# State-space layer and mixture of experts: 25 early blocks run among the last two pairs' routing

**Profile.** One profiled execution on the slowest core, in us unless ns is written; L12 is line 12 of the kernel. 1 busy time (PEld: TensorE's weight loads), 2 busy tenths in 40 slices (PEclk: granted clock), 3 DMA queues, 4 the chain that ended last, 5 costly groups with the idle time before them and its releaser, 6 DMA issues.

```text
span 330.3 us, 10872 instructions
## 1 busy us (share of the span) xinstructions
PE 284.6 (86%) x2945; PEld 254.2 (77%) x2946; DVE 204.3 (62%) x896; ACT 210.5 (64%) x728; POOL 139.8 (42%) x144
## 2 busy tenths in 40 slices
PE   2999999999999873115999999999999999997591
PEld 2976787887887752104999999999999999996481
DVE  2149688988988965663455656556656566752172
ACT  1674666666666522202788888888888888986064
POOL 1100004575575575760255545545454655444000
PEclk9979999999999987555899999999999999999687
DMA  6999900111111111111122222222222222200784
GB/s 229 277 339 349 444 12 18 55 56 45 46 56 44 46 55 44 53 61 46 43 74 72 67 83 61 67 80 67 66 81 67 71 72 64 49 14 9 250 293 93
DMA packets 25250, 33.18 MB, mean 100 GB/s; under 512 B 4299, under 2 KB 18020, under 8 KB 24832
## 3 DMA queue, kind: packets, MB, share of 16 engines
q1 hardware_dynamic: 20432, 23.29, 23.2%
q0 software_dynamic: 4352, 8.79, 7.8%
q10 hardware_dynamic: 432, 0.67, 0.7%
HBM read 21.76 MB, written 11.50 MB: 101 GB/s over the span
## 4 chain that ended last, share of the span: by engine, by line
PE 76%; DVE 7%; DMA 5%; issue 4%; ACT 3%; POOL 2%; SPq 1%; POOLq 0%; ACTq 0%; DVEq 0%
PE bank L707 18%; PE bank L729 18%; PE bank L702 4%; PE bank L526 4%; PE bank L503 4%; PE bank L512 3%; PE bank L755 3%; PE bank L691 3%; PE bank L719 3%; PE bank L551 2%; PE bank L564 2%; POOL xrows L1502 2%; PE bank L603 2%; PE bank L487 2%; PE bank L574 2%
## 5 line engine op out<-in xcount | busy, mean ns | idle before, releaser
L1518 POOL DMA_INDIRECT yrows<-shared,idi x72 | 74.7, 1037 | 83.1 <-ACT shared L1459 64.2
L1502 POOL DMA_INDIRECT xrows<-rows_all,sli x64 | 62.5, 977 | 75.8 <-DVE sli L1016 58.7
L1438 ACT ACTIVATE shared<-bank,shared 128x128 f32<-128x128 f32 x256 | 73.2, 369 | 20.7 <-PE bank L707 20.7
L707 PE MATMUL bank<-shared 128*128 128x128 f32 x512 | 69.3, 280 | 0.0
L729 PE MATMUL bank<-w2s,shared 128*128 x512 | 68.5, 277 | 0.0
L707 PEld LDWEIGHTS bank<-shared 128*128 128x128 f32 x512 | 63.9, 196 | 0.0
L729 PEld LDWEIGHTS bank<-w2s,shared 128*128 128x128 f32 x512 | 63.2, 194 | 0.0
L1204 DVE COPY shared<-w1s 128x644 f32 x64 | 32.9, 515 | 31.8 <-issue 31.1
L1423 ACT ACTIVATE shared<-bank 128x128 f32<-128x128 f32 x72 | 21.1, 293 | 17.2 <-PE bank L691 17.2
L1459 ACT ACTIVATE shared<-shared,idg 128x128 f32<-128x128 f32 x72 | 30.0, 419 | 1.4 <-DVE shared L1215 1.4
L691 PE MATMUL bank<-cst,shared 128*128 128x128 f32 x72 | 20.4, 284 | 8.2 <-DMA shared<-xrows 8.2
(11 more groups left out here) (195 smaller groups left out, 478.2 us busy)
## 6 DMA issues: line engine op xcount, KB each, us to landing
shared<-xrows SPq DMA_DIRECT2D x64, 70.0 KB
w1s<-in_w1T SPq DMA_DIRECT2D x1, 4128.0 KB, 25.3
w2s<-in_w2T SPq DMA_DIRECT2D x1, 4096.0 KB, 23.0
w1s<-yrows SPq DMA_DIRECT2D x8, 512.0 KB, 7.7
yrows<-shared,idi POOLq DMA_INDIRECT x72
xrows<-zrow SPq DMA_DIRECT2D x1, 1120.0 KB, 14.3
xp_all<-in_xp SPq DMA_DIRECT2D x1, 1024.0 KB, 7.7
w1s<-in_b SPq DMA_DIRECT2D x1, 1024.0 KB, 21.8
```

The costliest lines, as they stand in the source:

```text
L707: m = mm(bank[1 + u][:, f * P:(f + 1) * P], w[:, f * P:(f + 1) * P], xbT[u][:, :], start=True, stop=True)
L1438: m = act(hT[u][:, f * P:(f + 1) * P], bank[1 + u][:, f * P:(f + 1) * P], ACT.Gelu, bias=w[:, F + f:F + f + 1])
L1502: po.indirect_dma_start(out=xrows, out_offset=bass.IndirectOffsetOnAxis(ap=sli[:, g, k:k + 1], axis=0), in_=rows_all[:, g, :], in_offset=N ...
L1518: po.indirect_dma_start(out=yrows, out_offset=bass.IndirectOffsetOnAxis(ap=idi[r][:, 0:1], axis=0), in_=yw[r][:, :], in_offset=None, bound ...
```

**Starting point.**

| | before |
|---|---|
| median of 3 runs | 331.65 us (331.46 to 333.32) |
| profiled execution: time, span | 332.15 us, 330.3 us |
| PE / DVE / ACT / POOL busy | 284.6 / 204.3 / 210.5 / 139.8 us |
| mean granted TensorE clock | 0.926 of full speed |
| stage one, gap, expert blocks (start to end, about) | 0 to 123, 123 to 153, 153 to 310 us |

**Task.**

```python
# per chunk of the state-space layer
scores = einsum('bcihn,bcjhn->bcijh', Cc, Bc) * Lm * dtc
y = y_intra + y_cross + xp * D_param
y = (y / rms * norm_w * silu(z)) @ W_out.T
x = layernorm(x + y)
# experts
logits = -sum((x[:, :, None, :] - keys) ** 2, -1) + x @ rw.T + rb
topv, topi = top_k(logits, 4);  w = softmax(topv)
hidden = gelu(einsum('bld,efd->blef', x, w1) + b1)      # erf form
exp_out = einsum('blef,edf->bled', hidden, w2) + b2
fused = sum(w * take_along_axis(exp_out, topi), axis=2)
return layernorm(x + fused)
```

**Change tried.**

`NE` = 25 is the least number of full blocks that ten tiles' routing can give for any choice of experts. In iteration s = 7 the counts of pairs 0 to 4 go through thirteen VectorE steps to an early table of 25 blocks (expert and first row). The loop of stage one ends after s = 7. What is left of pairs 6 and 7 (scores, norm, router, slots, sends) is then written out on each engine among the steps of blocks 0 to 24. GpSimd's last 16 sends alternate with stores of results. The second table, of 39 full and 8 mixed blocks, is made from all counts less what the early blocks took, in pieces between the VectorE steps of blocks 10 to 17. SyncE fetches the first 25 blocks' rows after the early table is made and the 40 sends of those pairs have landed; before block 25 it waits for the second table and the other 24 sends. Pair 7's reciprocal root of the variance moves from ScalarE (logarithm and exponential) to a power on GpSimd. The steps of stage two use other PSUM banks (7; 3 and 4; 2 and 0), and `shared` is laid out so that the buffers of the two stages that live together do not overlap. The repeated loop of stage two begins at block 32 in place of 8.

```diff
+EARLY = 5
+NE = (EARLY * 2 * P * TOPK - E * (P - 1)) // P + 1
+NBF = NF - NE
...
+        def turned_rows():
+            return bank[7][:, 0:P]
+
+        def hidden_bank(u):
+            return bank[3 + u]
+
+        def out_bank(u):
+            return (bank[2], bank[0])[u][:, 0:D]
+
+        early_cnt, early_tab = bank[6][:, 320:320 + E], bank[1][:, 320:320 + 2 * NE]
 
...
             sp.wait_ge(tab_done, 1)
+            sp.wait_ge(s1["yi_mm"], NT - 2)
             for k in range(TOPK):
-                sp.wait_ge(sent[k], 16 * NT)
+                sp.wait_ge(sent[k], 16 * 2 * EARLY)
 
             def rows_in(s):
                 b = s
                 if not b.live(NBLK):
                     return
+                if b.peeled and b.off == NE:
+                    sp.wait_ge(tab_done, 2)
+                    for k in range(TOPK):
+                        sp.wait_ge(sent2[k], 16 * (NT - 2 * EARLY))
...
+            def early_counts():
+
+                pe.wait_ge(s1["acc_dve"], EARLY)
+                pe.wait_ge(s1["pl_dve"], EARLY)
+                mm(early_cnt, ones16[:, :], acc[EARLY % 2][:, :], start=True, stop=True).then_inc(cnt0_mm, 1)
+
+            def early_blocks():
+
+                pe.wait_ge(c1, 13)
+                pe.wait_ge(s1["pl_dve"], EARLY + 1)
+                mm(early_tab.rearrange("p (k b) -> p k b", k=2), ones[:, :], dg[:, 0:2, 0:NE], start=True, stop=True
+                   ).then_inc(tb0_mm, 1)
+
+            def counts():
+                pe.wait_ge(s1["acc_dve"], NP)
+                pe.wait_ge(s1["ys_dve"], NP)
+                mm(bank[5][:, 0:E], ones16[:, :], acc[NP % 2][:, :], start=True, stop=True).then_inc(cnt_mm, 1)
+
+            def blocks():
+                pe.wait_ge(c2, LINKS_DG)
+                mm(bank[5][:, 64:64 + 4 * NBP], ones[:, :], dg[:].rearrange("p k b -> p (k b)"),
+                   start=True, stop=True).then_inc(tb_mm, 1)
+
...
-            for s in range(1, NP + 4):
+            for s in range(1, NP):
...
+                if s == EARLY + 2:
+                    early_counts()
...
+            def moe(b):
+                step3(Step(0, 4, b, True))
+
+            scores(15)
+            y_cross(14)
+            y_cross(15)
+            y_intra(14)
+            y_transpose(6)
+            early_blocks()
+            out_product(6)
+            y_intra(15)
+            y_back(14)
+            x2_transpose(6)
+            y_back(15)
+            router(6)
             pe.wait_ge(tab_done, 1)
+            skip_products(7)
             pe.wait_ge(ld["w1"], 16)
             pe.wait_ge(ld["w2"], 16)
+            pe.wait_ge(s1["sum_dve"], NT * NC - 1)
             rows_transpose(Step(0, 4, 0, True))
-
-            run_steps(pe, step3, NF - 1, 4, LO3, N3)
+            positions(6)
+            pe.wait_ge(s1["sm0_dve"], NT)
+            pe.wait_ge(s1["sm1_dve"], NT)
+            moe(0)
+            pe.wait_ge(s1["cb_act"], NT)
+            pe.wait_ge(s1["bd_act"], NT)
+            moe(1)
+            y_transpose(7)
+            moe(2)
+            out_product(7)
+            for b in range(3, 7):
+                moe(b)
+            x2_transpose(7)
+            moe(7)
+            router(7)
+            moe(8)
+            moe(9)
+            positions(7)
+            counts()
+            for b in range(10, 16):
+                moe(b)
+            blocks()
+            for b in range(16, NE):
+                moe(b)
+            pe.wait_ge(tab_done, 2)
+
+            run_steps(pe, step3, NF - 1, 4, LO3, N3, first=NE)
...
+            def early_units():
+                ve.wait_ge(cnt0_mm, 1)
+                ve.tensor_copy(cnti[:], early_cnt).then_inc(c1, 1)
+
+            def early_shift():
+                ve.wait_ge(c1, 1)
+                ts_(nbi[:, 0, :], cnti[:], 7, None, ALU.arith_shift_right).then_inc(c1, 1)
+
+            def early_float():
+                ve.wait_ge(c1, 2)
+                ve.tensor_copy(nbf[:, 0, :], nbi[:, 0, :]).then_inc(c1, 1)
+
+            def early_scan():
+                ve.wait_ge(c1, 3)
+                ve.tensor_tensor_scan(cum[:], ones[:, 0:E], nbf[:, 0, :], 0.0, ALU.mult, ALU.add).then_inc(c1, 1)
+
+            def early_cut():
+                ve.wait_ge(c1, 4)
+                ts_(fulls[:, 1:E + 1], cum[:], float(NE), None, ALU.min).then_inc(c1, 1)
+
...
+            def early_table():
+                ve.wait_ge(tb0_mm, 1)
+                ve.tensor_copy(tb[:, 0, 0:NE], early_tab[:, 0:NE])
+                ve.tensor_copy(tbi[:, :, 0:NE], early_tab.rearrange("p (k b) -> p k b", k=2)).then_inc(tab_done, 1)
+
+            def last_var():
+
+                ve.wait_ge(s1["mv_dve"], NP)
+                ve.wait_ge(s1["rv_act"], NP - 1)
+                ts_(lnv[(NP - 1) % 2][:], mv[(NP - 1) % 2][:, :, 1], sm("eps")[:, 1:2], None, ALU.add).then_inc(var_dve, 1)
+
...
+            def units():
...
+            def halves():
...
+            causal0(15)
+            causal1(15)
+            residual(6)
+            res_stats(6)
+            res_moments(6)
+            early_table()
             ve.wait_ge(ld["w1"], 16)
             ve.wait_ge(ld["b2"], 16)
+            ve.wait_ge(s1["yi_mm"], NT - 2)
+            ve.wait_ge(tab_done, 1)
+            normed(6)
             take_w1(Step(0, 4, 0, True))
-
-            run_steps(ve, step3, NF - 1, 4, LO3, N3)
+            square_sums(6)
+            count_chosen(5)
+            logits(6)
+            best(6)
+            best_ids(6)
+            below_best(6)
+            one_hot(6)
+            pack_ids(6)
+            chosen(6)
+            y_scale(7)
+            y_add(7)
+            gates(6)
+            place(6)
+            slots(6)
+            gated(7)
+            moe(0)
+            moe(1)
+            count_chosen(6)
+            moe(2)
+            moe(3)
+            residual(7)
+            res_stats(7)
+            res_moments(7)
+            last_var()
+            moe(4)
+            moe(5)
+            normed(7)
+            square_sums(7)
+            for b in range(6, 9):
+                moe(b)
+            logits(7)
+            best(7)
+            best_ids(7)
+            below_best(7)
+            one_hot(7)
+            chosen(7)
+            moe(9)
+            count_chosen(7)
+            pack_ids(7)
+            moe(10)
+            place(7)
+            slots(7)
+            gates(7)
+            units()
+            moe(11)
+            shifts_of()
+            floats()
+            scans()
+            cuts()
+            moe(12)
+            owned()
+            behind()
+            experts()
+            firsts()
+            moe(13)
+            picks()
+            picked()
+            lows()
+            ends()
+            moe(14)
+            starts()
+            diagonals()
+            moe(15)
+            moe(16)
+            table()
+            rows_of()
+            row_table()
+            moe(17)
+            valid()
+            penalties()
+            halves()
+            for b in range(18, NE - 1):
+                moe(b)
+            ve.wait_ge(tab_done, 2)
+
+            run_steps(ve, step3, NF - 1, 4, LO3, N3, first=NE - 1)
...
+            log_ms(6)
+            inv_rms(6)
+            yT_copy(6)
+            yiT_copy(14)
+            log_var(6)
+            inv_dev(6)
+            yiT_copy(15)
+            x2_copy(6)
+            gate_exp(6)
+            square(7)
+            log_ms(7)
+            inv_rms(7)
+            act(warm[:], ones[:, 0:1], ACT.Gelu)
             bt_copy(Step(0, 4, 0, True))
-            run_steps(ac, step3, NF - 1, 4, LO3, N3)
+            moe(0)
+            moe(1)
+            yT_copy(7)
+            for b in range(2, 7):
+                moe(b)
+            x2_copy(7)
+            moe(7)
+            moe(8)
+            gate_exp(7)
+            run_steps(ac, step3, NF - 1, 4, LO3, N3, first=9)
...
+            def send_one(m_, i):
+                g, k = 2 * m_ + i // TOPK, i % TOPK
+                po.indirect_dma_start(out=xrows, out_offset=bass.IndirectOffsetOnAxis(ap=sli[:, g, k:k + 1], axis=0),
+                                      in_=rows_all[:, g, :], in_offset=None).then_inc((sent if m_ < EARLY else sent2)[k], 16)
+
+            def send(m_):
+                ready(m_)
+                for i in range(2 * TOPK):
+                    send_one(m_, i)
 
...
+            def last_root():
+                po.wait_ge(var_dve, 1)
+                po.tensor_tensor(rv[(NP - 1) % 2][:], lnv[(NP - 1) % 2][:], c("mhalf").broadcast_to([P, NC]), ALU.pow
+                                 ).then_inc(rv_pool, 1)
+
+            def moe(b):
+                give(Step(0, 4, b, True))
+
+            ready(6)
+            for i in range(4):
+                send_one(6, i)
+            moe(0)
+            send_one(6, 4)
+            send_one(6, 5)
+            moe(1)
+            last_root()
+            send_one(6, 6)
+            moe(2)
+            send_one(6, 7)
+            for b in range(3, 7):
```

(177 more changed lines are left out.)

92 lines of the change are left out of this document (41 added, 51 removed).

**Estimate beforehand.** Both long stages were taken as TensorE-bound, with the change acting on the stretch between them. 25 us of earlier start less 3 and 5 us gives 17 us gained, 331.65 to 314.6, say 315 us, range 307 to 322.

**Effect.** Change in run time: -4.5%.

The changed kernel takes 317.54 us (median of 10 runs, 315.55 to 318.52) against 331.95 us for the kernel before beside it: 14.4 us less, a ratio of 0.9546 (95% interval 0.952 to 0.9573). The profiled execution took 315.99 us, with a span of 314.2 us. It is among the quicker ones of this kernel, so times within profiles and medians can differ by 1 to 2 us.

What follows compares the result with a forecast made beforehand.

Steps and rivals of the forecast that it cites:

- Block 0 at about 127 us, 25 us earlier: Between the long stages: block 0 can start once the skip products are issued, near 127 us, 25 us earlier.
- The early table costs 2.5 us in iteration 7: VectorE in iteration 7: thirteen small dependent steps for the early table, put at 2.5 us.
- 3 us of TensorE work between blocks: TensorE among the early blocks: pair 7's products and the second table give back about 3 us.
- 5 us of VectorE and GpSimd delay, overlapping: Early blocks: VectorE's extra work and GpSimd's sends and stores cause overlapping delays, charged together at 5 us.
- the ScalarE loads: ScalarE among the Gelus: one exponential may cost a table load or two, with no time given.
- VectorE has 16 us of extra work in 10 us of slack: VectorE in 25 blocks: about 16 us of routing and table work goes where 10 us of slack is left.
- The half clock at the start of the blocks stays: TensorE at the first blocks: the half clock stays about as it was; no time given.
- The other side, blocks at over 3 us each until 335 us: First 25 blocks: VectorE's in-order queue makes each over 3 us, costing 28 us, ending near 335 us; slower 0.03.

**Why the prediction was right, and where its terms were off.**

I forecast 315 us, range 307 to 322, from 25 us of earlier start less 3 us of TensorE work and 5 us of delays. It is 317.54 us. **The main cause of the gain is that the blocks start 23.6 us earlier (first expert product at 129.7 instead of 153.3 us), and 8.2 us of that are given back over the 25 early blocks.** With the same two tables but all block steps put behind the routing again, the kernel took 326.77 us. So of the 14.4 us, 9.2 come from the overlap itself and about 5.2 to 5.6 (2.7 to 6.6 by the interval) from something that I hadn't separated: with an early table the first rows are fetched before the last sends have landed, and the 7.70 us between table product and first transposition vanish.

The mechanism held, and in the profiles the sum is 23.6 less 2.1 of TensorE work less 6.1 of delay, 15.4 us where I had 17. That what is given back came out at 8.2 us against my 8 is in part luck: the work was smaller than I said, the delay larger, and a shorter half clock at the first blocks hid some of it.

Point by point:

- *Block 0 at about 127 us, 25 us earlier.* I meant the first transposition, 152.16 us before. It ran at 123.98 us, 28.2 us earlier, but its product didn't follow: that came 23.6 us earlier, 1.4 us less than forecast. The copy of the transposed rows stands in ScalarE's queue behind pair 7's squares, logarithm and exponential and the Gelu table, and ran at 129.05 us. ScalarE itself waited for VectorE until 126.34 us and then worked for 2.7 us, 1.28 us of it the table load; before, that load was at 135.19 us, where nothing waited for it. TensorE stood 3.66 us. I had looked at VectorE's and GpSimd's queues and not at ScalarE's. This is read from the traces; no run moved these steps.
- *The early table costs 2.5 us in iteration 7.* It cost 1.5 us. The transposition of pair 6's gated tiles is 2.6 us later than before (115.16 and 117.76 us), but 1.1 us of that is there before the table's first step: VectorE's first gating step is already 1.1 us later (40.17 and 41.26 us), and the last one before the table still is (102.21 and 103.30 us). From there to the next gating step it is 12.28 us before and 13.80 us after. Where the 1.1 us come from stays open; in the six variants of the changed kernel they are 0.5 to 1.5 us. By the last product of stage one only 0.2 us were left (123.22 and 123.45 us), since two groups of products that had stood behind that transposition now run ahead of it, TensorE idles 1.8 instead of 2.4 us on the way, and the last product and those just ahead of it run at full clock (0.69 instead of 1.22 us).
- *3 us of TensorE work between blocks.* 2.1 us in the trace, the sum of the busy pieces of pair 7's two transpositions and two products, the positions, the counts and the table (0.54 us).
- *5 us of VectorE and GpSimd delay, overlapping.* With the ScalarE loads, which I had named and not priced, 6.1 us (8.2 less 2.1) over all 25 blocks, and 7.3 us from block 3 on, where the half clock plays no part. By the steps that took longer than 1.9 us, TensorE's own work taken off, it is 1.6 us at block 7 (VectorE waits for the root on GpSimd), 0.8 at block 10 (the counts wait for VectorE), 1.2 at block 11 (the table loads), 2.6 at blocks 14, 15, 18 and 19 (the weight copy stands behind the second table's steps) and 0.8 at block 22 (a store). So 5 of the 7.3 us reach TensorE through VectorE's queue. No one cause holds them all, though. Moving one root up in GpSimd's queue removed a 2.7 us wait on VectorE and won 0.9 us at block 25, as waits for stores grew from 1.8 to 3.4 us. Leaving out the exponential removed two table loads and won nothing in time. All of it with two stores put ahead of the sends brought 3.4 us, 314.18 us.
- *VectorE has 16 us of extra work in 10 us of slack.* Right in kind, too high in size. VectorE is busy for 39.0 of the 57 us between 130 and 187 us, about 11.5 us more than 25 blocks at 1.10 us need, and it pauses some 0.36 us ahead of each weight copy. At blocks 7, 14, 15, 18 and 19 that copy ends 0.1 us before TensorE begins. With the copy cut from 644 to 8 columns (on top of those three edits) the time fell by only 1.1 us and VectorE waited 5.2 us for stores; yet the short copies of blocks 12 to 15 were still the last thing to end before TensorE. So the number of small steps counts there, more than the columns copied. How the rest divides between VectorE and GpSimd's pace stays open.
- *The half clock at the start of the blocks stays.* In part. The first groups of eight products took 1.92, 1.91 and 1.87 us before (1.2 GHz, a mean granted clock of 0.51 of full over these 5.5 us), and 1.93, 1.53 and 1.10 us after; at full clock, as in later blocks, they take 1.06 us. Blocks 0 to 3 took 7.4 us before and 6.9 us after, 0.7 us of it pair 7's work: 1.1 us less, which I hadn't counted. With those three edits it was as before (1.94, 1.92, 1.86 us), so this part varies. The 29 us of mostly idle TensorE ahead of the blocks, at a mean clock of 0.56, are gone, and the mean over the span rises from 0.926 to 0.972.
- *The other side, blocks at over 3 us each until 335 us.* The 25 blocks came at 2.29 us on average; the worst single step was 3.8 us, at the wait for the root.

The Trainium skill, page "ScalarE: Activation LUTs", section "What ACT_TABLE_LOAD costs", states about 1283 ns for the load and about 1380 ns for a drain with it, 2.66 us for a switch. The load agrees with the 1.28 us of this trace. The drain doesn't appear: the exponential begins 0.02 us after the first load ends and the second load 0.02 us after the copy before it, and leaving both switches out won 1.1 us in those blocks. Here the measured 1.28 us for a load counts.

**What to carry to other kernels.**

Work that is sure whatever the data say can start before the data are complete; price the earlier start and the earlier fetch apart, since here about a third of the gain was that nobody waited for the fetch. When the steps of two stages are woven into in-order queues, read what stands ahead of the first step on every engine, the idle-looking one too. Where the profile names no releaser for TensorE's pauses, compare the ends of the other engines' steps with its starts: here one copy ended 0.1 us ahead time after time. And where several queues are each well filled (65 to 81% busy from 150 to 174 us), taking one wait away moves it to the next: only edits made together cleared the noise (3.4 us against 1.4, -0.1 and 0.9 us).

**What the runs showed of the hardware that I had not expected.**

The power of two values per partition on GpSimd took 0.76 us, where ScalarE's logarithm and exponential for it took 0.3 and 0.2 us. It keeps a logarithm and an exponential from standing between Gelus, where one exponential brought two table loads of 1.28 us, but it sits in a queue in which each send or store takes about 1.3 us. And the clock comes back after different lengths: in the kernel after, the third eight products already ran in 1.10 us; with the root moved up, two stores ahead of the sends and the last exponential left out, the same products, at 132.8 us, still took 1.86 us; executions of the kernel after had mean clocks from 0.956 to 0.977 and times from 315.55 to 319.53 us.
